# A last inverse transform on folded frequencies: half-width matmuls on TensorE, and sums and differences on VectorE

### What does this kernel compute?

```python
x, z = jnp.split(xz, 2, axis=1)                       # xz = in_proj(layernorm(x)), x and z: (B, 256, L)
xf = jnp.fft.fftn(x, axes=(-2, -1))                   # over 256 channels and 256 positions
xc = jnp.concatenate([xf.real, xf.imag], axis=1)
xc = lax.conv_general_dilated(xc, fft_conv_w, (1,), [(2, 2)], ...)   # 512 -> 512 channels, 5 taps
xc = silu(xc + fft_conv_b[None, :, None])
re, im = jnp.split(xc, 2, axis=1)
x_out = jnp.fft.ifftn(lax.complex(re, im), axes=(-2, -1))
z_out = jnp.max(silu(z), axis=-1, keepdims=True)
v = jnp.abs(x_out * z_out)
out_f = (v - mean(v)) / jnp.sqrt(var(v) + 1e-05)      # over positions
y = out + out_b[:, :, ::-1] + out_f                   # out, out_b: two selective scans
return jnp.einsum('bdl,od->blo', y, out_proj_w)
```

### What does the change do?

The transform S3 gets a folded input. VectorE forms it in `ZF` from the convolution's result `Z`: sums of frequencies k and 256 - k in columns 1 to 127, differences in columns 129 to 255, with frequencies 0 and 128 placed by hand. S3 then gives sums and differences in its two chunks of rows, so that S4 needs cosines for the sums and sines for the differences alone: each of its four matmuls has 256 columns instead of 512, two of them for the real half of the bank and two for the imaginary half. A small table, `odd`, is loaded for the differences. The fold stands in VectorE's order after the scans of unit 8, and the steps of the branch are dealt out anew: none in unit 8.

```diff
-    FFT_STEPS = [2, 2, 6, 7, 7, 6, 7, 7, 4, 4, 4, 4, 4, 4, 4, 4]
+    FFT_STEPS = [4, 3, 7, 7, 7, 6, 6, 4, 0, 4, 4, 4, 4, 6, 6, 4]
...
-        PARTS1, PARTS0, MAXZ = 5, 14, 9
+        PARTS1, PARTS0, MAXZ, FOLD = 5, 14, 9, 8
...
                         if k == 3:
-                            ins.then_inc(conv_out, 1)
-                            act.wait_ge(conv_out, i + 1)
+                            link(ins)
                             ins = act.activation(Z[:], Z[:], ACT.Silu)
...
+                                if j == S3:
+                                    pe.wait_ge(folded, i + 1)
-                            mm = pe.matmul(psF[:], lhsT=lhsT, rhs=rhs, start=n == 0, stop=n == len(mms) - 1)
+                            if j < S4:
+                                mm = pe.matmul(psF[:], lhsT=lhsT, rhs=rhs, start=n == 0, stop=n == len(mms) - 1)
+                            else:
+                                mm = pe.matmul(psF[:, n // 2 * 256:n // 2 * 256 + 256], lhsT=lhsT, rhs=rhs, start=n % 2 == 0, stop=n % 2 == 1)
...
-                        yield from stage(S3 + k, [(Z[:, m, s, kc * P:(kc + 1) * P], dft_s[:, m // 2, m % 2, :]) for m in range(4)])
+                        yield from stage(S3 + k, [(ZF[:, m, s, kc * P:(kc + 1) * P], dft_s[:, m // 2, m % 2, :]) for m in range(4)])
...
-                        yield from stage(S4 + k, [(U[:, kc, s, a * 256 + dc * P:a * 256 + (dc + 1) * P], dft_s[:, a, kc, :])
-                                                  for a in range(2) for kc in range(2)])
+                        part = lambda kc, a: U[:, kc, s, a * 256 + dc * P:a * 256 + (dc + 1) * P]
+                        even = dft_s[:, 0, 0, 0:256]
+                        yield from stage(S4 + k, [(part(0, 0), even), (part(1, 1), odd_s[:, 1, :]), (part(0, 1), even), (part(1, 0), odd_s[:, 0, :])])
...
+                def fold(i):
+
+                    dve.wait_ge(fft_evicted, i * FJOBS + S3)
+                    low, high = Z[:, :, :, 1:128], Z[:, :, :, 129:256][:, :, :, ::-1]
+                    dve.tensor_tensor(ZF[:, :, :, 1:128], low, high, ALU.add)
+                    dve.tensor_tensor(ZF[:, :, :, 129:256], low, high, ALU.subtract)
+                    dve.tensor_copy(ZF[:, :, :, 0:1], Z[:, :, :, 0:1])
+                    dve.tensor_copy(ZF[:, 0:2, :, 128:129], Z[:, 2:4, :, 128:129])
+                    dve.tensor_scalar(ZF[:, 2:4, :, 128:129], Z[:, 0:2, :, 128:129], -1.0, None, ALU.mult).then_inc(folded, 1)
+
                 def turn(i, has_last, has_next):
                     for s in range(UNITS):
                         scan(i, s, 0)
                         scan(i, s, 1)
+                        if s == FOLD:
+                            fold(i)
...
+    odd = np.where(k[:P, None] == 0, (-1.0) ** k[None, :], s[:P])
...
+        "odd": np.stack([odd, -odd], 1),
```

More of the change, by code:

```diff
@@ L154 @@
 class MambaConstants:
-    LOADS = 7
+    LOADS = 8
     FOLD_LOADS = 3
@@ L167, in __init__ @@
         self.wout = sb("wout", [P, 2, DM])
+        self.odd = sb("odd", [P, 2, L])
         self.small = sb("small", [P, 96])
@@ L176, in load @@
         for dst, name in ((self.winT, "winT"), (self.small, "small"), (self.xp, "xpT"), (self.dtT, "dtT"), (self.wout, "woutT"),
-                          (self.ident, "ident")):
+                          (self.ident, "ident"), (self.odd, "odd")):
             sp.dma_start(dst[:], t[name]).then_inc(self.loaded, 16)
@@ L208, in mamba_fft @@
         winT_s, dft_s, wf_s, wk, xp_s, dtT_s, wout_s = consts.winT, consts.dft, consts.wf, consts.wk, consts.xp, consts.dtT, consts.wout
-        small_s, ident = consts.small, consts.ident
+        small_s, ident, odd_s = consts.small, consts.ident, consts.odd
         negA = sb("negA", [P, 2, 32])
@@ L219, in mamba_fft @@
         U = sb("U", [P, 2, 2, 512])
-        Z = sb("Z", [P, 4, 2, L])
+        Z, ZF = sb("Z", [P, 4, 2, L]), sb("ZF", [P, 4, 2, L])
         V, V2 = sb("V", [P, 4, L]), sb("V2", [P, 4, L])
@@ L244, in mamba_fft @@
         job_ready, job_evicted = sem("job_ready"), sem("job_evicted")
-        fft_ready, fft_evicted, conv_out, z_taken = sem("fft_ready"), sem("fft_evicted"), sem("conv_out"), sem("z_taken")
+        fft_ready, fft_evicted, z_taken = sem("fft_ready"), sem("fft_evicted"), sem("z_taken")
+        folded = sem("folded")
         index_ready, gathered, moe_step, moe_stored = sem("index_ready"), sem("gathered"), sem("moe_step"), sem("moe_stored")
```

### What did one profiled run look like?

How to read it: one execution, slowest core, us unless ns; L and a number is a source line. 1 busy time by engine, 2 the same in 40 slices (tenths; PEclk the granted TensorE clock), 3 DMA queues, 4 the chain that set the end, 5 groups by cost and what they waited for, 6 DMA issues and landing times. The chain is left out here.

```text
span 2739.5 us, 28065 instructions
## 1 busy us (share of the span) xinstructions
PE 2195.1 (80%) x9417; PEld 1359.7 (50%) x9417; DVE 1952.3 (71%) x2098; ACT 1196.5 (44%) x2026; POOL 907.9 (33%) x549
## 2 busy tenths in 40 slices
PE   3603869899898989989899881278989999899987
PEld 2303624333343433334343330167778887778876
DVE  5710157988889798898979884767768676686765
ACT  1002455646555664655555541434333434333332
POOL 0063035766566575656657670000000000000000
PEclk7856989999899999999999995588989999899998
DMA  7002332333233332323323325300000000000000
GB/s 262 0 22 71 99 116 108 123 118 124 102 139 102 117 120 101 139 102 139 102 108 129 106 82 137 100 1 12 20 1 19 0 19 19 0 19 0 15 12 5
DMA packets 110231, 206.21 MB, mean 75 GB/s; under 512 B 10488, under 2 KB 87475, under 8 KB 93152
## 3 DMA queue, kind: packets, MB, share of 16 engines
q1 hardware_dynamic: 104288, 195.90, 20.2%
q0 software_dynamic: 5888, 9.61, 1.8%
HBM read 181.72 MB, written 27.26 MB: 76 GB/s over the span
## 5 line engine op out<-in xcount | busy, mean ns | idle before, releaser
L400 POOL TENSOR_TENSOR m_h<-m_h,m_crow 128x1024 f32<-128x1024 f32 x256 | 596.4, 2352 | 430.4 <-DVE m_h L707 251.5
L714 DVE TENSOR_TENSOR_SCAN m_h<-m_dA,m_h 128x1024 f32<-128x1024 f32 x256 | 571.9, 2275 | 162.4 <-ACT m_dA L498 159.1
L644 PE MATMUL m_psY<-m_h,mc_ident 128*128 128x512 f32 x768 | 364.7, 612 | 34.3 <-DVE m_h L720 29.9
L498 ACT ACTIVATE m_dA<-m_delta,m_negA 128x510 f32<-128x510 f32 x512 | 325.0, 677 | 107.6 <-DVE m_h L714 106.8
L707 DVE TENSOR_TENSOR m_h<-m_brow,m_dx 128x2048 f32<-128x2048 f32 x128 | 336.8, 2631 | 5.2 <-PE m_psY L644 4.8
L613 PE MATMUL m_psF<-m_G,mc_wf 128*128 128x512 f32 x640 | 300.6, 617 | 16.1 <-ACT m_Z L509 16.1
L644 PEld LDWEIGHTS m_psY<-m_h,mc_ident 128*128 128x128 f32 x768 | 147.8, 194 | 226.7 <-issue 181.2
L1453 PE MATMUL a_bank<-a_XT,a_M 128*128 128x128 f32 x1536 | 208.2, 289 | 46.9 <-DVE a_XT L1778 46.3
L1453 PEld LDWEIGHTS a_bank<-a_XT,a_M 128*128 128x128 f32 x1536 | 193.5, 202 | 66.4 <-DVE a_XT L1778 49.3
L1628 ACT ACTIVATE a_QT<-a_bank 128x256 f32<-128x256 f32 x192 | 74.6, 389 | 347.3 <-PE a_bank L1453 347.3
L613 PEld LDWEIGHTS m_psF<-m_G,mc_wf 128*128 128x128 f32 x640 | 122.4, 196 | 192.7 <-issue 163.3
(11 more groups left out here) (314 smaller groups left out, 3247.0 us busy)
## 6 DMA issues: line engine op xcount, KB each, us to landing
m_brow<-bc_scratch SPq DMA_DIRECT2D x64, 1024.0 KB, 4.9
m_crow<-bc_scratch SPq DMA_DIRECT2D x64, 1024.0 KB, 4.6
cr_convw<-in_convw SPq DMA_DIRECT2D x1, 5120.0 KB, 22.8
e_w<-in_w SPq DMA_DIRECT2D x16, 256.0 KB, 2.9
slots_scratch<-r_zeros SPq DMA_DIRECT2D x1, 2560.0 KB, 9.4
e_xs<-slots_scratch SPq DMA_DIRECT2D x8, 320.0 KB, 4.9
rows_scratch<-e_ys POOLq DMA_DIRECT2D x8, 320.0 KB, 4.6
xrows<-in_x SPq DMA_DIRECT2D x4, 512.0 KB, 5.1
```

The source lines that it names most:

```text
L400: pool.tensor_tensor(hs, hs, crow[:, g % 2, 2 * k:2 * k + 2, :], ALU.mult).then_inc(hc_done, 1)
L498: ins = act.activation(dA[:, e % 2, n, :, 1:], dr, ACT.Exp, scale=negA[:, r, k:k + 1])
L644: mm = pe.matmul(psY[:, c, :], lhsT=ident[:], rhs=turned(h[:, un % NB, n, :]), start=False, stop=un >= 14 and n == last - 1)
L714: dve.tensor_tensor_scan(hq, dA[:, k].rearrange("p n s l -> p (n s l)"), hq, 0.0, ALU.mult, ALU.add).then_inc(scan_done, 1)
```

### How fast was the old version?

| | before |
|---|---|
| median of the runs | 2739.73 us |
| the profiled execution's own time | 2741.3 us |
| its span | 2739.5 us |
| mean granted TensorE clock | 0.887 |
| TensorE (PE) busy | 2195.1 us, 80% |
| VectorE (DVE) busy | 1952.3 us, 71% |
| ScalarE (ACT) busy | 1196.5 us, 44% |
| GpSimd (POOL) busy | 907.9 us, 33% |

### What did the forecast say?

The prediction had TensorE and VectorE taking turns at setting the time; other gains and costs offset, leaving 4 us a turn of small waits, 8 x 4 = 32 us saved: 2708 us, between 2675 and 2744.

### Faster or slower?

Run time stayed within half a per cent, down by 0.28%.

The kernel after takes 2731.2 us (median of 20 runs, 2724.78 to 2733.52), the kernel before 2740.76 us in the same comparison. The ratio is 0.9972, with a 95% interval of 0.9961 to 0.9982: faster by 0.3%, 9.6 us between the two medians, where 32 us were forecast.

What follows compares the result with a forecast made beforehand.

Steps and rivals of the forecast that it cites:

- TensorE saves 7 us a turn: Last transform: four jobs, each four 512-column matmuls cut to four of 256, save about 4 x 1.8 = 7 us per turn.
- 4 us a turn out of the small waits of units 11 to 14: VectorE's small waits in units 11 to 14 shrink by about 4 us a turn, 8 x 4 = 32 us in all.
- The fold: VectorE before unit 9's input: two operations of 1.2 us each and three tiny ones, 2.9 us per turn, after a SiLU wait.
- The moved steps: Five matmul steps leave units 5 to 7 for units 0 to 2; gains there are offset by the fold and later units.
- the earlier end of the convolution: With steps moved out of units 5 to 7, the convolution ends about 2.5 us sooner; the fold before unit 9 eats this.
- the earlier first job: Unit 5 gains from an earlier first convolution job about as much as units 0 to 2 get later.

### Why the direction was right and the size wrong

**The cause of the result.** The change is 9.6 us faster because three effects add up, of which only the first helps. The new table of steps, put alone into the kernel before, took 2692.8 us against 2741.1 us: 48 us faster. The half-width last transform on top of it, without the fold, took 2714.1 us: 21 us slower, although TensorE has 7 us less to do in each of the eight turns. The fold on VectorE, on top of both, is the kernel after with 2731.2 us: 17 us slower still. (The sizes belong to this order: with the fold in place, TensorE's old amount of work took 2720.4 us, so the narrower jobs cost 11 us there.) The forecast had the opposite split: a gain from the half width, and a table that does no more than pay for its own delays. That the kernel got faster at all, as forecast, is thus luck, and the time lies within half a per cent of the kernel before, an outcome that was given a chance of 0.21.

**TensorE saves 7 us a turn: right, but not on the path.** The four jobs of the last transform run in half the old time. A unit is counted from its first scan to the next unit's; units 9 to 15 of a turn take 61.6 us before, 61.5 us after, and 61.5 us too with the table alone and full-width jobs. In the last two VectorE has no wait there; its own operations set the pace. So the saved time became a wait: TensorE's idle time ahead of the next turn's first sums is 6.59 us after, against 0.79 us with the table alone (and 3.25 us in the kernel before).

**That wait was not free, and the prediction left it out.** Behind it the granted TensorE clock is 0.50 of full speed (1.2 of 2.4 GHz). Four matmul records of the first sums take 3.78 us, the next eight 4.18, and VectorE then waits 3.04 us for the sums of the turn before; with the table alone these are 1.99, 3.60 and 0.78 us, and unit 1 takes 10.9 us instead of 12.8. With 5.2 us of useless matmuls in the wait, and nothing else changed, the clock stays at 1.00, VectorE waits 0.78 us, and the kernel takes 2715.8 us: 15 us faster than the change as it was made. The Trainium skill (TensorE: Matmul & The Clock Gate, section "HAM oscillation — how this bites in real kernels") describes a matmul loop that waits in each round, so that each round starts at the slower clock; the trace agrees, with 0.50 to 0.52 in the first four records behind the wait of each of the six turns of the loop, and 1.00 there with the useless matmuls. The kernel before has the slow start as well (four records in 3.4 to 3.8 us), but there two transform steps fewer stand, in unit 0, ahead of the sums that VectorE needs in unit 1, and VectorE waits at most 0.76 us for them in the turns of the loop.

**The step that failed: 4 us a turn out of the small waits of units 11 to 14.** The prediction took its whole 32 us from these waits of VectorE for decays, 4 us in each of eight turns. The waits did go, from 4.2 us to nothing in one turn. But they went with the table alone too, and with the half of it for units 8 to 15 alone, so the half width was not needed for it; and the time did not go with them: units 9 to 15 gave 0.1 us a turn where 4 were forecast. VectorE's own operations there grew by as much, 2.4 us in one addition and 1.6 us in those that form the next units' inputs (what lengthened these was not tested). Units 10 to 13, in which the four waits lie, fell only from 34.7 to 32.2 us, and unit 14 rose from 9.2 to 11.6 us, where a VectorE addition of 1,024 elements, ahead of the next turn's inputs, took 3.62 us instead of 1.20, while GpSimd multiplied states by C. Moving a gather of GpSimd by one unit took the addition to 1.60 us and unit 14 to 9.4 us, but the kernel gained only 4 us, as VectorE was then held up in unit 15 and waited longer for TensorE in unit 1.

**The fold: priced right, and exposed.** Its two large operations took 1.22 and 1.21 us (1.2 forecast), all five 2.5 us (2.9 forecast), and VectorE stood 4.0 us for the SiLU, as foreseen. Without the fold the kernel took 2714.1 us, so it costs 17 us, 2.1 us a turn. The wait itself costs little: without the fold VectorE waits about as long, 4.07 us, for the decays that ScalarE writes behind the same SiLU.

**The moved steps: the direction of each piece right, their sum wrong.** The forecast counted five matmul steps moved from units 5 to 7 into units 0 to 2; the tables show four (20 become 16, and 10 become 14). It let the earlier end of the convolution, 2.5 us, be eaten by the fold, and the earlier first job by later units 0 to 2. In the turns of the loop the last convolution result was evicted 93.3 us after the turn's first scan before, 87.4 us with the table alone and 89.6 us after. With the table alone the wait ahead of unit 9's scan fell from 8.20 to 2.79 us and the one ahead of unit 5's from 7.65 to 2.46 us, while units 0 to 3 grew by only 2.1 us: 6.1 us a turn net. With only the later half of the table, for units 8 to 15, in the kernel before, unit 8 stayed at 15.9 us and the kernel took 2725.6 us, so about 35 of the 48 us need the early half (by the ratios, 0.995 and 0.9824), the one that ends the convolution sooner; the early half was not run by itself. In the kernel after, the fold and the slow start take most of it back.

### What carries over to other kernels?

When a change removes work and also moves work, price the move first and by itself: here the order of the steps was worth 48 us, and the removed work cost 21 us on top of it. Work taken from an engine that then waits for another is worth zero at best; where that engine is TensorE, look at the granted clock behind the longer wait and at who needs its first results. A VectorE operation with two large inputs should be looked at together with what GpSimd is doing at that time, since here 2.4 of the 4.2 us of recovered waits came back as an addition that was held by GpSimd.

### What did the hardware show that had not been expected?

- Extra matmuls, thrown away, made the kernel faster: 12 x 0.43 us a turn, and 2715.8 us instead of 2731.2 us. Doubling the work of all four jobs gave 2720.4 us.
- The addition that began at 1137.62 us and took 3.62 us was held until a GpSimd product had ended: two of them ran from 1135.50 to 1140.15 us, and the addition ended at 1141.24 us, 1.1 us later, about its usual length. With a gather of GpSimd moved by one unit the two products ended at 1144.35 us and the addition at 1145.44 us, again 1.1 us later. The Trainium skill (SBUF — State Buffer, section "SBUF: two separate sides", under "Reading the diagram") says that a VectorE operation with two SBUF inputs and a GpSimd instruction that reads SBUF exclude each other for the whole instruction; the trace agrees, with 3.62 us against 1.20 us for the same addition.
- VectorE's additional busy time is not all work: this addition and its twin in unit 5 are busy for 32.7 us in the scan stage after and for 18.0 us before, with the same 15 operations. What holds them up is shown as busy time here, not as a wait.
